# Searches inside the attention passes, projections inside the column softmax, small operations moved between engines

### What does this kernel compute?

```python
# block 1: cumulative attention, and a router with two biases
keys_weight = keys_weight / jnp.cumsum(keys_weight, axis=1)
pooled_keys = jnp.cumsum(keys_weight * keys, axis=1)
...
logits = jnp.einsum('bsh,he->bse', x, router_w) + router_b + load_balancer
# block 2: 16 heads of width 8, causal: 6 dot, 4 hyperbolic, 6 cosine
outs.append(_sdpa(q[:, :N1], k[:, :N1], v[:, :N1], 1.0 / math.sqrt(HD)))
outs.append(_hyp_attn(q[:, N1:N1 + N2], k[:, N1:N1 + N2], v[:, N1:N1 + N2], curvature))
outs.append(_sdpa(qn, kn, v[:, N1 + N2:], math.sqrt(HD)))
# block 3, attention: softmax over the rows of each column, then the sum over columns
scores = jnp.einsum('neax,nebx->neab', Q, K)
A = jax.nn.softmax(scores, axis=2)
Out = jnp.einsum('neab,neax->neax', A, V)
# block 3, feed-forward: 8 heads of width 64, each weighted by a top-3 router
q = (x @ Wq).reshape(b, t, H, DH).transpose(0, 2, 1, 3)
kv = (x @ Wkv).reshape(b, t, 2, H, DH).transpose(2, 0, 3, 1, 4)
attn = jax.nn.softmax(jnp.einsum('bhid,bhjd->bhij', q * scale, k), axis=-1)
```

### What does the change do?

- **Block 1.** The reciprocals of the running sums become a Ln and an Exp on ScalarE, in pieces of 512; VectorE does both first scans ahead. The router's biases are spread once by two products and added by VectorE.
- **Block 2, inputs and end.** Root and reciprocal become Ln and Exp on ScalarE. So does the last division.
- **Block 2, passes.** `row_extremes` is gone. `paired_pass` does a pass with the search of other heads inside: the cosine pass holds dot's maxima (four items, a head of one sequence each, per pair), then the maxima are stored, then the dot pass holds hyp's minima in its first two pairs, none in the third. It is unrolled, loads are double-buffered. A round is two scores, four pieces of the search of at most 512 columns (three PSUM buffers, before two of 2048), and two sums. Scores have two PSUM buffers, before three.
- **Block 3, parts.** Six contiguous stores; the loads of the column softmax now gather 16 pieces of 256 bytes per row.
- **Column softmax.** Four of the six joining operations go to GpSimd, the minimum and the reciprocal stay on VectorE. Sums run eleven tiles behind, one PSUM bank holds them, the copy comes at tile 10. fp and pv are gone: three projections per head ("side") run on TensorE after tiles 3, 8 and 13, ScalarE copies them out one tile later, SyncE stores them; GpSimd stages their 128 tokens.
- **Start of the output.** The turning of the router's weights runs one step ahead, and ScalarE makes the copies.

```diff
@@ cumulative_attention
+                    steps(act.activation(cols(inv, c), cols(sums, c), ACT.Ln))
+                    act.activation(cols(inv, c), cols(inv, c), ACT.Exp, scale=-1.0).then_inc(inverted, 1)
...
-                    steps(dve.reciprocal(sums[:, at], sums[:, at]))
@@ router_logits, route_softmax
-        for k, b in enumerate(biases or []):
-            mm = pe.matmul(out, ones, b, start=False, stop=(k == len(biases) - 1))
...
+                    spread = b_sb[:, k, :].unsqueeze(1).to_broadcast([128, NT, NE1])
+                    steps(dve.tensor_tensor(logit[:, :, :], logit[:, :, :] if k else logits, spread, ALU.add))
@@ head_inputs
-                    act.activation(f[:, n % 4, :], f[:, n % 4, :], ACT.Sqrt).then_inc(rooted, 1)
+                    steps(act.activation(f[:, n % 4, :], f[:, n % 4, :], ACT.Ln))
+                    act.activation(f[:, n % 4, :], f[:, n % 4, :], ACT.Exp, scale=-0.5).then_inc(rooted, 1)
...
-                    steps(dve.reciprocal(f[:, n % 4, :], f[:, n % 4, :]))
@@ paired_pass (new)
+    SP_RING, P_RING, M_RING, PER_N = 2, 4, 3, 2
+    chunks = [(i, o, min(CH, (i + 1) * 128 - o)) for i in range(ST) for o in range(0, (i + 1) * 128, CH)]
...
+                def extreme(u):
...
+                    if u >= M_RING:
+                        pe.wait_ge(reduced, u - M_RING + 1)
...
+                    mm = pe.matmul(m_ps[:, u % M_RING, 0:w], qm[half(u % 2), x % 2, i * 128:(i + 1) * 128],
+                                   km[half(u % 2), x % 2, o:o + w], start=True, stop=not diagonal)
...
+                    for n in range(0, nh, 2):
+                        if n + 2 < nh:
+                            score(hp, n + 2)
+                            score(hp, n + 3)
+                        for u in range(PER_N * n, min(PER_N * (n + 2), n_units[hp])):
+                            extreme(first_unit[hp] + u)
+                        weigh(hp, n)
+                        weigh(hp, n + 1)
@@ causal_attention
-        row_extremes(nc, "dot_max", dot_loads, 48, N_DOT, m, ALU.max, masks["neg_qk"], ident_b)
...
+        paired_pass(nc, "cos", cos_loads, 48, (HEADS - N_DOT - N_HYP) // 2, N_DOT + N_HYP, values, o_dram, z_dram, masks["neg_kq"], ident_b,
+                    dict(items=[pairs_of(hp) for hp in range(N_DOT // 2)], loads=dot_loads, rows=48, heads=N_DOT, m=m, op=ALU.max,
...
-            small(nc, "divide", [("dve", lambda e: e.reciprocal(z[:, :], z[:, :])),
+            small(nc, "divide", [("act", lambda e: e.activation(z[:, :], z[:, :], ACT.Ln)),
+                                 ("act", lambda e: e.activation(z[:, :], z[:, :], ACT.Exp, scale=-1.0)),
@@ column_softmax_sums
-    NHD, G, RING, E_RING, LAG = B * 16, 8, 3, 12, 10
+    NHD, G, RING, E_RING, LAG = B * 16, 8, 3, 12, 11
...
-                                sp.dma_start(dst[at, p, :], src[stack[slot], :, bass.ds(head, 1), :].rearrange("x e n -> x (e n)"))\
-                                  .then_inc(loaded[p], 16)
+                                sp.dma_start(dst[at, p, :].rearrange("x (c e t) -> x c e t", c=16, e=1),
+                                             src[stack[slot], :, :, bass.ds(head, 1), :]).then_inc(loaded[p], 16)
...
+                        if t % ST in SIDE_AT:
+                            side(seg, t // ST, SIDE_AT.index(t % ST))
...
+                            act.activation(side_sb[:, e % 2, kind, :], side_ps[:, :], ACT.Copy).then_inc(side_copied, 1)
...
-                                if t % ST == LAG + 2 and h == 0 and (seg.it is not None or t >= ST):
+                            if t % ST == LAG - 1 and h == 0 and (seg.it is not None or t >= ST):
@@ embed_attention
-            (W["W" + n], 1.0, W["b" + n], [(q, g, dram[q, :, :, c, :]) for q in range(3) for c, g in enumerate(groups)])
+            (W["W" + n], 1.0, W["b" + n], [(q, slice(0, 128), dram[q, :, :]) for q in range(3)])
```

532 lines of the change are left out of this document (317 added, 215 removed).

### What did one profiled run look like?

How to read it: one execution, slowest core, us unless ns; L and a number is a source line. 1 busy time by engine, 2 the same in 40 slices (tenths; PEclk the granted TensorE clock), 3 DMA queues, 4 the chain that set the end, 5 groups by cost and what they waited for, 6 DMA issues and landing times. The chain is left out here.

```text
span 7715.2 us, 82833 instructions
## 1 busy us (share of the span) xinstructions
PE 5338.0 (69%) x23111; PEld 1825.7 (24%) x23111; DVE 5234.0 (68%) x5896; ACT 3855.8 (50%) x5302; POOL 1488.6 (19%) x695
## 2 busy tenths in 40 slices
PE   5466669959746777743233326666665799999999
PEld 2122234333211111100000101111112344444443
DVE  3688744453478400478888649999994388888887
ACT  4333222223430366349889539999993233333333
POOL 0244400000010000000000000000000177777776
PEclk7777789969865688655555669999998799999999
DMA  0000000000012111100000021110112211111110
GB/s 16 4 0 0 4 19 0 14 0 0 4 68 47 25 23 26 35 19 0 12 1 0 34 45 22 22 22 19 20 22 78 91 28 28 28 28 28 28 26 13
DMA packets 75941, 174.05 MB, mean 23 GB/s; under 512 B 38626, under 2 KB 46958, under 8 KB 67278
## 3 DMA queue, kind: packets, MB, share of 16 engines
q1 hardware_dynamic: 75614, 170.09, 9.3%
HBM read 118.80 MB, written 51.23 MB: 22 GB/s over the span
## 5 line engine op out<-in xcount | busy, mean ns | idle before, releaser
L1705 ACT ACTIVATE cs_E<-cs_s_ps,cs_neg 128x1024 f32<-128x1024 f32 x1024 | 1140.7, 1114 | 120.8 <-DVE cs_neg L1756 120.7
L1756 DVE TENSOR_REDUCE cs_neg<-cs_s_ps 128x1 f32<-128x1024 f32 x1024 | 1173.0, 1216 | 27.1 <-PE cs_s_ps L1667 17.3
L2024 ACT ACTIVATE da_P<-da_P 128x1024 f32<-128x1024 f32 x512 | 541.2, 1057 | 932.1 <-DVE da_P L2099 913.2
L2065 POOL TENSOR_TENSOR da_psum<-da_psum,da_P 128x1024 f32<-128x1024 f32 x384 | 905.5, 2358 | 365.4 <-ACT da_P L2024 331.5
L2082 DVE TENSOR_REDUCE da_mx<-da_s_ps 128x1 f32<-128x1024 f32 x512 | 623.9, 1220 | 198.5 <-PE da_s_ps L1948 198.4
L1667 PE MATMUL cs_s_ps<-cs_q,cs_k 64*128 64x512 bf16 x2048 | 405.6, 394 | 413.2 <-ACT cs_E L1705 394.0
L1289 PE MATMUL hypb_o_ps<-hypb_P,hypb_vq 128*32 128x512 f32 (+3 forms) x640 | 193.6, 933 | 607.6 <-DVEq L1503 404.3
L2099 DVE TENSOR_TENSOR da_P<-da_s_ps,da_lift 128x1024 f32<-128x1024 f32 x512 | 600.7, 1215 | 4.9 <-PE da_s_ps L1952 3.4
L2062 POOL TENSOR_TENSOR da_psum<-da_P 128x1024 f32<-128x1024 f32 x64 | 150.3, 2349 | 2346.7 <-ACT da_P L2024 2346.6
L1948 PE MATMUL da_s_ps<-da_k,da_q 64*128 64x512 f32 x2048 | 553.2, 618 | 22.5 <-DMA da_v<-vf 15.9
L1678 PE MATMUL cs_r_ps<-cs_E,cs_w 128*32 128x512 f32 x4096 | 549.1, 610 | 1.3 <-DVE cs_w L1739 1.3
(11 more groups left out here) (425 smaller groups left out, 8987.7 us busy)
## 6 DMA issues: line engine op xcount, KB each, us to landing
da_q<-qf SPq DMA_DIRECT2D x32, 512.0 KB, 7.0
da_k<-kf SPq DMA_DIRECT2D x32, 512.0 KB, 9.0
cs_q<-q_parts SPq DMA_DIRECT2D x384, 32.0 KB
cs_k<-k_parts SPq DMA_DIRECT2D x384, 32.0 KB
qf<-fp_out SPq DMA_DIRECT2D x4, 2048.0 KB, 6.3
kf<-fp_out SPq DMA_DIRECT2D x4, 2048.0 KB, 6.3
vf<-pv_V SPq DMA_DIRECT2D x32, 256.0 KB, 3.4
da_v<-vf SPq DMA_DIRECT2D x16, 512.0 KB, 11.4
```

The costliest lines, as they stand in the source:

```text
L1705: act.activation(E[:, seg.slot(t, E_RING), h, :], s_ps[:, seg.slot(u, RING, 2), :], ACT.Exp, bias=neg[:, g, j, h:h + 1], accum_out=z[:, g, ...
L1756: dve.tensor_reduce(neg[:, g, j, h:h + 1], s_ps[:, seg.slot(u, RING, 2), :], AX.X, ALU.max, negate=True).then_inc(maxed, 1)
L2024: act.activation(P[:, g % RING, :, :], P[:, g % RING, :, :], ACT.Exp).then_inc(exped, 1)
L2065: pool.tensor_tensor(psum[:, :, :], psum[:, :, :], P[:, g % RING, :, :], ALU.add).then_inc(pooled, 1)
```

### How fast was the old version?

| what | before |
|---|---|
| time, median of 3 runs (lowest to highest) | 7710.29 us (7709.41 to 7713.49) |
| the profiled execution's own time | 7716.94 us |
| its span | 7715.2 us |
| mean granted clock of TensorE | 0.818 of full speed |
| busy: TensorE, VectorE, ScalarE, GpSimd | 5338, 5234, 3856, 1489 us |

### Did it help?

The kernel now needs 5.8% less time.

| what | before | after |
|---|---|---|
| median of 4 runs (lowest to highest) | 7711.03 us (7709.41 to 7713.49) | 7265.34 us (7249.45 to 7277.39) |
| the profiled execution, its span | 7716.94, 7715.2 us | 7271.85, 7270.1 us |
| mean granted clock of TensorE | 0.818 | 0.845 |

The ratio is 0.9421 (95% interval 0.94 to 0.9441). The forecast of 7190 is 75 us too fast; the time lies inside the range of 7060 to 7310. Between the two profiled executions 445 us are gone, where the steps add up to 518. Executions of the changed kernel spread over 28 us, those of the kernel before over 4.

A forecast was written before the change was run, and what follows sets the result against it. Stages stand one behind another, two bound by VectorE, two by ScalarE, the column softmax by VectorE. Terms -26 -32 -38 -19 -5 +1 -270 -75 +48 -102 = -518 from 7716.94 give 7199, as median 7190; range 7060 to 7310.

The forecast's parts named there:

- The parts' layout: Parts' stores and softmax's first loads: -75 us from six contiguous stores, 18 left for landing; +13 for the first loads.
- The round: Paired passes: TensorE works in order and waits for VectorE's reduction, having three buffers for four products.
- The pairs: Paired passes: five pairs with a search at 120 us each, a sixth without at 67; the passes' whole term -270.
- Together P = 120 us per pair: Paired passes, 40 rounds per pair: sums 36 us, scores 28, search pieces with their wait 56; TensorE ends last.
- one ramp of 16 us for both passes: Paired passes: a first stretch at TensorE's lower clock, 16 us, counted once.
- The sixth pair: Paired passes: the pair without a search, set by ScalarE at 67 us.
- Rival C: Paired passes at half clock: P = 200 us per pair, +400, 7590 us in all; chance 0.08.
- Starts, joins and stores: Paired passes: two starts and stores at 30 us each, joining the groups' extremes 20, a first low-clock stretch 16.
- Head inputs: Head inputs: sixteen reciprocals, 53.6 us, leave VectorE; ScalarE's new passes cost 21; between -54 and -32, taken as -38.
- Column softmax: Column softmax: 37.8 us per head plus 2.0 stalls, 0.4 collecting copy, 0.3 ScalarE copies: 40.5 against 39.4, +35 in all.
- GpSimd's small operations: Column softmax: joining operations on 16 columns, taken at 0.15 us each; at 1.18 some 45 us more in the stage.
- Queue: Column softmax: at 6.8 ns per run a head's 5120 runs last 35 us, hidden inside its 40.5.

The follow-up runs named there:

- e9_twotwo: The changed kernel with two of a round's four search pieces ahead of the scores and two behind them: 7159.93 us, 0.9272.
- e3_pool: The changed kernel with GpSimd's two subtractions per step of the head inputs put on VectorE: 7249.67 us, 0.9397.
- e1_between: The changed kernel with the fourth search piece of each round moved from ahead of both sums to between them: 7326.36 us, 0.9494.
- best: The changed kernel with e9_twotwo, e3_pool, hyp's searches spread three, three, two over the dot pairs, and products over 48 to 54 rows without clearing: 7132.63 us, 0.9251.
- e2_split: The changed kernel with the three projections per head in the column softmax cut into eight pieces at eight tiles: 7242.68 us, 0.9384.
- e6_outside: The changed kernel with the projections taken out of the column softmax into two stages behind it, as before the change: 7285.93 us, 0.9437.
- e7_parts: The changed kernel with the parts' old layout, stores in 256-byte pieces and loads in 4 KB runs: 7325.61 us, 0.949.
- best2: The version best with the 64 rows and the clearing of the tiles back: 7139.5 us, 0.9254.

### Why was the prediction right and wrong?

- **Direction, bound and most terms: right.** Six of the nine measured steps lie within 7 us of their terms. The parts' layout is better by 12: the stores' stage is 80 us shorter instead of 75, since less than the 18 us set aside was needed for a landing, and the first load is some 7 us dearer instead of 13. The table loads that were named as a sign of being wrong did not come: ScalarE loads a table once (1.28 us) ahead of its first work in the cumulative attention and in the head inputs, and none between Ln and Exp.
- **The round: right.** Order on TensorE, three buffers, a wait for VectorE's reduction: 2.97 us against 3.06 drawn, and e9_twotwo removes it by order alone.
- **The pairs: mis-sized, 742.6 for six pairs against 667.** Two errors, in the step "Together P = 120 us per pair". In an execution of the same code a pair without a fall of the clock lasts 124.4 us (e3_pool, 2543.1 to 2667.5): 4 us were missed, and the sum has no term for the search's 64 mask products per pair. The other 9 per pair are the clock. The sum had one ramp of 16 us for both passes; the trace has 9 to 34 us at 1.2 GHz at the start of each of the five (a mean clock of 0.90 and 0.89 in the passes, where near 0.85 had been named as the sign). The sixth pair took 74.5 instead of 67, which was ScalarE's busy time alone. Rival C foresaw a lower clock and took too large a size: whole pairs at the lower level, and a fifth was. Its reason, that waits bring the clock down, is borne out by e9_twotwo and e1_between only in part: the clock also fell in best, which hardly waits, and for no more than 14 us at a time between pairs in e3_pool and e2_split, which wait as before. What decides it stays open. Starts, joins and stores came out 14 us under their 96 (857.8 less 742.6, and less 33 us ahead of the first search that the four stretches of before leave out).
- **Head inputs: mis-sized, -14 instead of -38.** The step counted what leaves VectorE and ScalarE's new passes by their own durations. It took VectorE's remaining subtractions at the duration of before, though shortening the step pushes them beside GpSimd's. VectorE's rows close the sum: the reciprocals take 53.6 us away, the two subtractions add 25.8 (49.5 instead of 23.7), and the waits for ScalarE add 12.8 (33.3 instead of 20.5), together -15 against -14 measured. For ScalarE the sum had allowed 16, so the miss is the subtractions. e3_pool gives 11 us back, though VectorE takes over GpSimd's two for 22.
- **Column softmax: right, partly by errors that cancel.** A plain head lasts 40.5 us, as forecast, against 39.6 before (39.4 read in the earlier trace rows). Without the side work it lasts 38.0 (e6_outside) where the sum has 38.2. The stalls at tiles 3, 8 and 13 add 2.37 (0.87, 0.71 and 0.79, medians over the heads: the idle time and the 0.08 us by which reductions otherwise overlap) instead of 2.0, and some 0.2 is left for ScalarE's copies instead of 0.3. The stage's +41 against +35 is made otherwise than the sum has it: 29 us in 30 heads at 1.0 instead of 1.1 each, 5 more where the loop turns (19 us over plain heads in all, 13 before), and 6 at the end, where the last copy comes 24.4 us behind the one before instead of 18.0. The sum had no term for the last two.
- **GpSimd's small operations: 0.20 to 0.22 us**, against 0.15 chosen and 1.18 as the bound; from 4240 to 5440 us no engine waited for them.
- **Queue: right.** The first load came 20.6 us after its issue for 3072 runs, 6.7 ns per run against 6.8, and a head's loads stayed hidden (e7_parts).

### What carries over to other kernels?

When work is woven into a pass, write down one round in the order of the engine that runs it: spreading four pieces over the round, where three buffers held them, was worth another 105 us here, with not an instruction less. Price a stage that comes out denser with the operations that will newly stand side by side, not with their durations of before. And give such a pass the lower clock at the start of each pair and a range for it, not one ramp: executions of the same code differ by 21 us in the two passes.

### What did the runs show of the hardware?

- A VectorE subtraction of two SBUF operands, 128x512, took 0.685 us alone (e3_pool) and 1.52 to 1.58 on the mean beside GpSimd's subtractions, which grew from 1.18 to 1.30 us and from 1.21 to 1.58. The Trainium skill, "GPSIMD Engine Reference", section "1. Specifications", says that GpSimd shares its SBUF interfaces with VectorE, with contention for instructions with two SBUF inputs; the trace agrees.
- TensorE's clock fell to 0.50 while TensorE was busy 1.1 to 2.0 of every 2 us, at different places in executions of the same code, and fell less where it waited less (e1_between, e9_twotwo, best2). The Trainium skill, "TensorE: Matmul & The Clock Gate", section "A second HAM failure mode: psum-queue depth-cycling", ascribes such swings to short idle times between groups of products; the runs in which TensorE waits less agree with that, and best, in which it waits as little as in best2 and the clock fell twice for 24 us, does not.
- Products with 32 weight columns each, 512 wide: the two sums that write the PSUM partitions 0 to 63 (x4 in the rows) took 1.05 us by themselves (e1_between), and the four that write all 128 (x8) took 1.06 next to each other.
- Once its queue was full SyncE issued loads of 256-byte runs at 6.0 ns per run (22 loads of 128 runs, 4172.8 to 4189.7 us), those of 512 bytes took 6.8 to issue and stores of 256-byte runs 3.8: in these three rows the length of a run didn't set the price of a load, and loads were dearer than stores. That the direction is the reason is not shown, since the transfers differ in shape too.
